# New planned durations, hand-over times and value-product pairing in the stream merge of a conv-attention-ffn kernel

## The chip, the cores and the metric

The kernel runs on one core of one Trainium2 chip. The metric is the device time of one execution in microseconds; the kernel before took 3795.69 us, the median of three runs that lie between 3791.31 and 3797.09 us.

## What is computed

The input is eight images of 128 channels and 32 x 32 pixels, so 1024 tokens each. Three layers follow one another, each an 8-head attention over the tokens of one image, heads 16 wide. Cut to what matters:

```python
# conv: group norm, softmax attention over all 1024 keys, projection
weight = softmax(einsum('bct,bcs->bts', q * scale, k * scale)); a = einsum('bts,bcs->bct', weight, v)
x = (x + proj(a)) / sqrt(2)
# attn: token layer norm, causal softmax attention
t = t + softmax(where(causal, -inf, q @ k.T / 4)) @ v @ w_proj.T + b_proj
# ffn: token layer norm, three-tap token convolution, attention over the 16 best keys of each query
_, idx = top_k(logits, 16); out = softmax(q * scale @ k[idx].T) @ v[idx]
t = t + out @ wo_w.T + wo_b
```

There are 3 x 8 x 8 = 192 heads, 64 of each kind.

## The kernel before

A head is worked in eight query tiles and eight key tiles of 128 tokens. First, TensorE fills a query-by-key score tile (`score_tile`, matmul L1174, causal mask L1177) into one of two PSUM buffers. VectorE reads it. For conv and attn heads it takes one row maximum (`tile_max`, L1092). For ffn heads it takes four passes that find the 16 best keys: `a` (eight best, L1096) and `b` (drop them, L1103) read the score buffer, `c` and `d` (L1107, L1111) work on an SBUF copy; ScalarE turns that copy into a mask (L952). The buffer is free after `b`, or after the maximum. The negated maxima are transposed (`max_rows`, L1183) and copied into the q stack (`maxrow`, L957).

Then TensorE computes the transposed scores in blocks of 512 queries (`score_block`, L1200; for ffn four mask matmuls more, L1206; for attn a mask, L1203) into two PSUM banks, ScalarE takes the exponential of each (`exps`, L947) into a ring of four key tiles, and TensorE multiplies a finished key tile by the values (`values`, L1219): for each of its four column groups of 17 columns two matmuls, eight instructions, accumulated in one PSUM bank over the eight key tiles. After the last one ScalarE copies the result out (`head_done`, L964) and TensorE turns it (`turn`, L1226). Between heads stand each layer's epilogue (`transpose_mix`, `project`) and prologue (norm, with `centre`, `variance` L1253 and `scale`; then q, k, v).

Time is planned in steps, one key tile of one head each: step s is key tile s mod 8 of head s div 8. `ORDER` fixes the heads: 14 conv, 8 attn, 8 conv, then mixed groups that settle into ffn, attn, conv; when conv and then attn run out, ffn heads are left. `ITEMS` gives each piece of work a due step. `merge` (its own scheduling loop, from L435) writes the order of each engine's queue, which the chip then follows strictly. For each engine it holds several streams (blocks, fills, values, prologue and so on). It looks at the head of every stream whose needs are already placed, computes the earliest planned start t, and takes the one with the least t + 0.05 x due step (`EAGER`). The engine whose choice starts first places it. A piece is planned to hold its engine for `LASTS` or `length`, and others may use its result after that plus 0.06 us. Nothing of the planned times reaches the chip, only the orders and which buffer each fill uses; the waits are semaphores. With `PAIRS` (False before) the values of an even key tile also need, in the plan, the exponentials of the next odd one. In `values` itself the wait stays on its own key tile.

Of the kernel before, what the change touches and what calls it, by code (L numbers as in the profile page):

```python
# [14 lines left out]
TILES = T // P  # L15
# [31 lines left out]
LAG = 2  # L47
# [5 lines left out]
def halves(layer, j):  # L53

    if layer != "attn":
        return [(0, 0), (1, 0)]
    if j < TILES // 2:
        return [(0, P * j), (1, 0)]
    return [(1, P * j - HALF)]
# [15 lines left out]
def all_heads():  # L75
    out, exps, rank, done = [], 0, {"x": 0, "ffn": 0}, dict.fromkeys(LAYERS, 0)
    for kind in ORDER:
        at = done[kind]
        if at < HEADS * IMAGES:
            of = kind if kind == "ffn" else "x"  # L80
            out.append(Head(len(out), kind, at // HEADS, at % HEADS, exps, rank[of]))
            exps += exps_before(kind, TILES)
            rank[of] += 1
            done[kind] += 1
    assert len(out) == len(LAYERS) * HEADS * IMAGES
    return out


HEAD = all_heads()
N = len(HEAD)  # L90
# [178 lines left out]
def turn_step(g):  # L269
    return TILES * (g + 1) + 2  # L270
# [88 lines left out]
for _b in HEAD:  # L359
# [7 lines left out]
    "pe": [(s + 0.1 + 0.3 * n, "block", HEAD[s // TILES], s % TILES, n)  # L367
           for s in range(TILES * N) for n in range(len(halves(HEAD[s // TILES].kind, s % TILES)))]
    + [(fill, "tile", HEAD[g], u, 0) for (g, u), (_, _, fill) in PLANNED.items()]
    + [(s + LAG + 0.8, "values", HEAD[s // TILES], s % TILES, 0) for s in range(TILES * N)]  # L370
    + [(turn_step(b.g) + 0.95, "turn", b, 0, 0) for b in HEAD]
    + [(max_step(b.g) + 0.95, "max_rows", b, 0, 0) for b in HEAD],
    "act": [(s + 0.35 + 0.3 * n, "exps", HEAD[s // TILES], s % TILES, n)
# [12 lines left out]
    + [(16 * (i - 1), "load", i, 0, 0) for i in range(1, IMAGES)],  # L386
}
LASTS = {
    "block": 0.22, "tile": 0.44, "values": 0.46, "turn": 0.4, "max_rows": 0.5, "transpose_mix": 1.0, "project": 0.9,
    "centre": 0.9, "variance": 0.4, "scale": 0.9, "group": 0.1, "project_q": 0.9, "project_k": 0.9, "project_v": 1.1,  # L390
    "exps": 0.57, "mask": 1.06, "copy": 1.06, "head_done": 0.4, "rows_out": 0.3, "maxrow": 1.02, "mix_out": 0.6,
    "residual": 0.65, "group_out": 1.2, "centred_out": 1.2, "variance_out": 0.2, "scale_out": 0.6, "convolve_own": 3.4,
    "q_out": 0.65, "k_out": 0.65, "v_out": 0.6, "q_upper": 1.06, "k_upper": 1.06, "q_middle": 1.06, "k_middle": 1.06,
    "a": 1.22, "b": 1.29, "c": 1.22, "d": 1.29, "fold": 0.9, "channel_moments": 1.9, "group_variance": 0.5, "group_scale": 0.5,
    "invert": 1.65, "normalise": 0.45, "negate": 1.3, "halve": 2.6, "residual_added": 1.27, "convolve_others": 4.3,
    "variance_eps": 0.2, "rsqrt": 1.65, "gn_rsqrt": 0.6, "diagonals": 1.9, "rescale": 1.27, "q_rest": 2.13, "q_lower": 2.13,
    "k_rest": 2.13, "k_lower": 2.13, "fetch": 0.12, "store_q": 0.2, "store_k": 0.2, "store": 0.1, "load": 0.1,
}
LATE = {"fetch": 3.2, "store_q": 4.0, "store_k": 4.0, "load": 3.0, "store": 3.0}

NEEDS = {
# [21 lines left out]


EAGER = 0.05
PAIRS = False
X_HEADS = [b for b in HEAD if b.kind != "ffn"]
EXPS = [("exps", b.g, j, n) for b in HEAD for j in range(TILES) for n in range(len(halves(b.kind, j)))]
COPY_LIST = [(b, u) for begin, _, b, name, u in PASSES if name == "copy"]
# [5 lines left out]
def merge():  # L435

    streams = {}
    for engine, items in ITEMS.items():
        for item in items + STEPS[engine]:
            at, name, of, u, n = item  # L440
# [15 lines left out]
    free = dict.fromkeys(lists, 0.0)  # L456
    done, order = {}, {e: [] for e in lists}
    buffers, buffer_of, out = [("start", None), ("start", None)], {}, {}
    prologue_order = sorted(PROLOGUES.values(), key=lambda c: c.order)
    emptied = [None]  # L460
    done["start"] = 0.0

    def key(name, of, u, n=0):
        if name == "block" or name == "exps":
            return name, of.g, u, n
        if isinstance(of, Chain):
            return name, of.kind, of.image, u or 0
        return name, of.g if isinstance(of, Head) else of, u

    def needs(name, of, u, n):  # L470
# [39 lines left out]
        if name == "values":  # L510
            last = u | 1 if PAIRS else u
            out = [key("exps", of, last, len(halves(of.kind, last)) - 1)]
# [51 lines left out]

    def length(name, of, u, n):
        if name == "block":
            return 0.22 if of.kind == "conv" else 0.44 if of.kind == "ffn" else 0.26 - 0.05 * (u % 4) * (n == 0)
        if name == "exps":
            return 0.57 if of.kind != "attn" or (u < 4 and n) else 0.2 + 0.09 * (4 - u % 4)
        if name == "tile":  # L570
            return 0.45 if of.kind != "attn" else 0.15 + 0.05 * u
        if name == "values":
            return 0.54 if of.kind != "attn" else 0.14 + 0.04 * (TILES - u)
        if name == "max":
            return 1.15 if of.kind == "conv" else 0.08 + 0.143 * (u + 1)
        return LASTS[name]

    def start(engine, item):
        at, name, of, u, n = item
        t = free[engine]  # L580
        if name in EMPTIED_BY and emptied[0] is not None:
            if emptied[0] not in done:
                return None
            t = max(t, done[emptied[0]] + 0.06)
        for k in needs(name, of, u, n):
            if k not in done:
                return None
            t = max(t, done[k] + 0.06)
        return t

    left = sum(len(v) for lists_ in lists.values() for v in lists_)
# [1 line left out]
    while left:  # L593
        best = None
        for e in lists:
            for i, stream in enumerate(lists[e]):
                if place[e][i] < len(stream):
                    item = stream[place[e][i]]
                    t = start(e, item)
                    if t is not None:  # L600
                        score = (t + EAGER * item[0], t)
                        if e not in choice or score < choice[e][0]:
                            choice[e] = (score, i, item, t)
        assert choice, [(e, lists[e][i][place[e][i]][1:2]) for e in lists for i in range(len(lists[e])) if place[e][i] < len(lists[e][i])]
        e = min(choice, key=lambda e: choice[e][3])
        _, i, item, t = choice[e]
        choice.clear()
        at, name, of, u, n = item
        place[e][i] += 1
        left -= 1  # L610
        free[e] = t + length(name, of, u, n)
        k = key(name, of, u, n)
        done[k] = free[e] + LATE.get(name, 0.0)
        order[e].append(item[1:])
        if name in EMPTIED_BY:
            emptied[0] = key(EMPTIED_BY[name], of, u)
        if name == "tile":
            b = min((done.get(k, 1e9), i) for i, (k, _) in enumerate(buffers))[1]
            out[of.g, u] = (b, buffers[b][1])
            user = "b" if of.kind == "ffn" else "copy" if (of.g, u) in COPY_NUMBER else "max"  # L620
            buffers[b] = (key(user, of, u), (of, u))
    return order, out, free


ORDERS, BUFFER, _ = merge()
TENSOR_ORDER, SCALAR_ORDER, VECTOR_ORDER, POOL_ORDER, SYNC_ORDER = (ORDERS[e] for e in ("pe", "act", "dve", "pool", "sp"))

# [724 lines left out]
```

## Time and profile before

| | |
|---|---|
| median of three runs | 3795.69 us (3791.31 to 3797.09) |
| profiled execution, its own time | 3789.72 us |
| its span, first to last instruction | 3787.8 us |
| busy PE, DVE, ACT, POOL | 84%, 89%, 68%, 24% of the span |
| mean granted TensorE clock | 0.892 |

PE is TensorE, DVE VectorE, ACT ScalarE, POOL GpSimd. The profiled execution lies 6 us under the median. A busy share is an average over the whole span; what bounds the kernel changes in the course of it, so busy time is read by stretch.

### The profile page before, as it was taken

What the parts mean: (1) busy time and instruction counts of PE and PEld (TensorE: products, weight loads), DVE (VectorE), ACT (ScalarE), POOL (GpSimd) and SP (SyncE); (2) the same over time, 40 slices, a digit from 0 to 9 for tenths busy, and PEclk for the clock granted to TensorE, in tenths of its full rate; (3) what the DMA queues carried; (4) which work ended last, traced back from release to release, by engine and by line L of the source; (5) the groups of instructions that cost most, each with busy time, mean ns of one, the idle gap of its engine ahead of it and who ended that gap; (6) DMA issues with size and microseconds to landing.
All of it is one profiled execution on the core that took longest, in us unless ns stands there. A gap on an engine that the chain in (4) does not pass through costs nothing. (4 is left out here: it accounts for less than half of the span.)

```text
span 3787.8 us, 67730 instructions
## 1 busy us (share of the span) xinstructions
PE 3179.5 (84%) x26260; PEld 1367.0 (36%) x26260; DVE 3378.5 (89%) x4183; ACT 2587.2 (68%) x4385; POOL 905.2 (24%) x1198
## 2 busy tenths in 40 slices
PE   6999988998898888988889988888888777776564
PEld 2334333443344333433334433443334333332222
DVE  5756699999999999999999899999999899989996
ACT  4887776886677866777667766677667665565454
POOL 1242421431123311232113321133112321121001
PEclk9999999998899998999989989998889887767676
DMA  4121130210001210111001111011000110010000
GB/s 141 43 97 35 42 103 24 93 59 22 27 18 59 88 32 22 55 55 55 27 22 59 55 52 32 18 59 55 28 23 21 47 56 26 9 51 19 5 1 6
DMA packets 76302, 165.00 MB, mean 44 GB/s; under 512 B 8912, under 2 KB 9168, under 8 KB 75984
## 3 DMA queue, kind: packets, MB, share of 16 engines
q1 hardware_dynamic: 75264, 159.42, 12.5%
q8 instruction: 210, 3.44, 0.4%
q10 hardware_dynamic: 720, 1.25, 0.1%
q14 instruction: 108, 0.88, 0.1%
HBM read 80.94 MB, written 79.69 MB: 42 GB/s over the span
## 5 line engine op out<-in xcount | busy, mean ns | idle before, releaser
L947 ACT ACTIVATE p_exp<-score_t 128x512 f32<-128x512 f32 (+3 forms) x2816 | 1510.0, 569 | 518.5 <-PE score_t L1206 314.1
L1200 PE MATMUL score_t<-qstack,kstack 98*128 98x512 bf16 (+3 forms) x2816 | 1052.3, 392 | 163.5 <-issue 87.6
L1092 DVE TENSOR_REDUCE rowmax<-score 128x1 f32<-128x1024 f32 (+7 forms) x1024 | 1000.5, 980 | 203.3 <-PE score L1174 130.1
L1174 PE MATMUL score<-kstack,qstack 96*128 96x512 bf16 (+3 forms) x2816 | 900.3, 404 | 244.9 <-DVE picked L1103 146.3
L1219 PE MATMUL o_acc<-p_exp,v 128*17 128x256 f32 (+3 forms) x12288 | 862.4, 359 | 11.9 <-ACT p_exp L947 8.6
L1096 DVE MAX8 best<-score 128x8 f32<-128x1024 f32 x512 | 627.3, 1225 | 108.3 <-PE score L1174 107.0
L952 ACT ACTIVATE unpicked<-picked 128x1024 bf16<-128x1024 f32 x512 | 538.6, 1053 | 239.7 <-DVE picked L1111 238.7
L852 POOL TENSOR_TENSOR inv_sum<-rows,neg_one 128x8 f32<-128x8 f32 x192 | 318.4, 1658 | 1570.8 <-ACT rows L970 1570.8
L1107 DVE MAX8 next_best<-picked 128x8 f32<-128x1024 f32 x512 | 622.3, 1215 | 0.0
L1103 DVE MATCH_REPLACE8 picked<-best,score 128x1024 f32<-128x1024 f32 x512 | 621.5, 1214 | 0.3 <-issue 0.3
L1111 DVE MATCH_REPLACE8 picked<-next_best,picked 128x1024 f32<-128x1024 f32 x512 | 618.5, 1208 | 0.0
L1200 PEld LDWEIGHTS score_t<-qstack,kstack 98*128 98x128 bf16 x2816 | 277.6, 100 | 748.5 <-ACT p_exp L947 391.6
L1174 PEld LDWEIGHTS score<-kstack,qstack 96*128 96x128 bf16 x2816 | 230.9, 102 | 600.3 <-issue 288.1
L1206 PE MATMUL score_t<-cb,unpicked 128*128 128x128 bf16 x4096 | 436.8, 233 | 0.0
L1206 PEld LDWEIGHTS score_t<-cb,unpicked 128*128 128x128 bf16 x4096 | 348.2, 105 | 197.5 <-issue 69.2
L1219 PEld LDWEIGHTS o_acc<-p_exp,v 128*17 128x17 f32 x12288 | 215.5, 96 | 371.7 <-issue 243.5
L957 ACT ACTIVATE qstack<-side 2x1024 bf16<-2x1024 bf16 x192 | 195.3, 1017 | 143.5 <-PE side L1183 141.3
L1183 PE MATMUL side<-cb,negmax 128*2 128x128 bf16 x1536 | 137.6, 242 | 52.4 <-POOL negmax L882 30.2
L1183 PEld LDWEIGHTS side<-cb,negmax 128*2 128x2 bf16 x1536 | 100.2, 92 | 125.7 <-issue 69.8
L876 POOL TENSOR_SCALAR neg_top<-best 128x8 f32<-128x8 f32 x64 | 15.7, 246 | 458.3 <-DVE best L1096 458.0
L1177 PE MATMUL score<-cb 128*128 128x128 bf16 x512 | 118.7, 232 | 0.0
L1226 PE MATMUL side<-cf,head_out 128*128 128x128 f32 x384 | 79.1, 288 | 44.8 <-ACT head_out L964 38.7
(98 smaller groups left out, 2019.6 us busy)
## 6 DMA issues: line engine op xcount, KB each, us to landing
qstack<-q_rows SPq DMA_DIRECT2D x192, 192.0 KB, 2.6
kstack<-k_rows SPq DMA_DIRECT2D x192, 192.0 KB, 2.8
q_rows<-qparts SPq DMA_DIRECT2D x24, 768.0 KB, 3.5
k_rows<-kparts SPq DMA_DIRECT2D x24, 768.0 KB, 3.3
q_rows<-qparts SPq DMA_DIRECT2D x24, 512.0 KB, 4.5
k_rows<-kparts SPq DMA_DIRECT2D x24, 512.0 KB, 4.2
q_rows<-qparts SPq DMA_DIRECT2D x24, 256.0 KB, 4.6
k_rows<-kparts SPq DMA_DIRECT2D x24, 256.0 KB, 4.4
```

The lines of the kernel that those rows point to most:

```text
L852: nc.gpsimd.tensor_tensor(inv_sum[:, b.g % 2, :], rows[:, b.g % 2, :, D], neg_one[:], ALU.pow).then_inc(inv_ready, 1)
L947: nc.scalar.activation(p_exp[:, s % RING, half * HALF + lo:(half + 1) * HALF], score_t[:, u % 2, lo:HALF], ACT.Exp, scale=SCALE[b.kind]).t ...
L952: nc.scalar.activation(unpicked[:, b.rank % 2, u, :], picked[:, u % 2, :], ACT.Relu, bias=1.0, scale=1e-38)\
L1092: nc.vector.reduce_max(rowmax[:, b.rank % 4, u:u + 1], flat[BUFFER[b.g, u][0]][:, 0:w], AX_X).then_inc(x_used, 1)
L1096: nc.vector.max(best[:, b.rank % 2, u, :], flat[BUFFER[b.g, u][0]]).then_inc(first_best, 1)
L1103: nc.vector.match_replace(picked[:, u % 2, :], best[:, b.rank % 2, u, :], flat[BUFFER[b.g, u][0]], REMOVED).then_inc(f_used, 1)
L1107: nc.vector.max(next_best[:, u % 2, :], picked[:, u % 2, :]).then_inc(second_best, 1)
L1111: nc.vector.match_replace(picked[:, u % 2, :], next_best[:, u % 2, :], picked[:, u % 2, :], REMOVED)\
L1174: ins = nc.tensor.matmul(dst[:, half, 0:w], q, kstack[0:ROWS, to, half * HALF:half * HALF + w], start=True, stop=not masked)
L1200: ins = nc.tensor.matmul(dst[:, lo:HALF], k, qstack[0:ROWS_M, to, half * HALF + lo:(half + 1) * HALF], start=True, stop=not (diagonal or b ...
L1206: ins = nc.tensor.matmul(dst[:, i * P:(i + 1) * P], unpicked[:, b.rank % 2, 4 * half + i, j * P:(j + 1) * P], mask_ident, start=False, sto ...
L1219: ins = nc.tensor.matmul(o_acc[c * RUN:c * RUN + D + 1, first * RUN:OW], v[:, b.n, b.image % 2, j, b.head, :], p_runs[:, s % RING, first:T ...
```

## The change

Only the planning code changes; no instruction is added, removed or altered in shape. Value products of an even key tile get the due step of the odd one that follows, and `PAIRS` is set. The planned durations get new values. The 0.06 us of hand-over becomes a figure for each engine that produces (`AFTER`), added where the result is made available.

```diff
-    + [(s + LAG + 0.8, "values", HEAD[s // TILES], s % TILES, 0) for s in range(TILES * N)]
+    + [((s | 1) + LAG + 0.8 + 0.01 * (s % 2), "values", HEAD[s // TILES], s % TILES, 0) for s in range(TILES * N)]
...
 LASTS = {
-    "block": 0.22, "tile": 0.44, "values": 0.46, "turn": 0.4, "max_rows": 0.5, "transpose_mix": 1.0, "project": 0.9,
-    "centre": 0.9, "variance": 0.4, "scale": 0.9, "group": 0.1, "project_q": 0.9, "project_k": 0.9, "project_v": 1.1,
-    "exps": 0.57, "mask": 1.06, "copy": 1.06, "head_done": 0.4, "rows_out": 0.3, "maxrow": 1.02, "mix_out": 0.6,
...
-    "a": 1.22, "b": 1.29, "c": 1.22, "d": 1.29, "fold": 0.9, "channel_moments": 1.9, "group_variance": 0.5, "group_scale": 0.5,
...
+    "turn": 0.29, "max_rows": 0.56, "transpose_mix": 0.51, "project": 0.98, "centre": 0.98, "variance": 1.8, "scale": 0.98,
+    "group": 0.1, "project_q": 0.95, "project_k": 0.95, "project_v": 1.02,
+    "mask": 0.95, "copy": 0.95, "head_done": 0.28, "rows_out": 0.18, "maxrow": 1.04, "mix_out": 0.49, "residual": 0.57,
...
+    "a": 1.14, "b": 1.2, "c": 1.14, "d": 1.2, "fold": 0.9, "channel_moments": 2.0, "group_variance": 0.5, "group_scale": 0.7,
...
 }
+
+AFTER = {"pe": 0.27, "act": 0.19, "dve": 0.18, "pool": 0.14, "sp": 0.1}
...
-PAIRS = False
+PAIRS = True
...
         if name == "block":
-            return 0.22 if of.kind == "conv" else 0.44 if of.kind == "ffn" else 0.26 - 0.05 * (u % 4) * (n == 0)
+            return 0.25 if of.kind == "conv" else 0.48 if of.kind == "ffn" else 0.22
         if name == "exps":
-            return 0.57 if of.kind != "attn" or (u < 4 and n) else 0.2 + 0.09 * (4 - u % 4)
+            return 0.49 if of.kind != "attn" or (u < 4 and n) else 0.02 + 0.118 * (4 - u % 4)
         if name == "tile":
-            return 0.45 if of.kind != "attn" else 0.15 + 0.05 * u
+            return 0.46 if of.kind != "attn" else (0.18, 0.22, 0.26, 0.27, 0.35, 0.4, 0.44, 0.5)[u]
         if name == "values":
-            return 0.54 if of.kind != "attn" else 0.14 + 0.04 * (TILES - u)
+            return 0.51 if of.kind != "attn" else 0.06 + 0.5 * (TILES - u) / TILES
         if name == "max":
-            return 1.15 if of.kind == "conv" else 0.08 + 0.143 * (u + 1)
+            return 1.13 if of.kind == "conv" else 0.06 + 0.133 * (u + 1)
...
-            t = max(t, done[k] + 0.06)
+            t = max(t, done[k])
...
-        done[k] = free[e] + LATE.get(name, 0.0)
+        done[k] = free[e] + LATE.get(name, AFTER[e])
```

## Rows read from the trace of the kernel before

**Rows 1.** The page: busy us of each engine, share of the span, instructions.

```profile
PE 3179.5 (84%) x26260; PEld 1367.0 (36%) x26260; DVE 3378.5 (89%) x4183; ACT 2587.2 (68%) x4385; POOL 905.2 (24%) x1198
```

**Rows 2.** Busy us by stretch: PE, PEld, DVE, ACT, POOL; clock, DMA share, GB/s.

```profile
100.00:447.00 347.00, 344.39 (x2868) 134.71 (x2869) 215.47 (x212) 269.22 (x501) 117.97 (x156) 0.99 0.18 59
...
1000.00:2000.00 1000.00, 877.20 (x7366) 379.02 (x7364) 941.94 (x1171) 719.57 (x1225) 242.39 (x328) 0.92 0.13 42
...
3000.00:3300.00 300.00, 227.97 (x2001) 103.46 (x2002) 288.64 (x376) 186.98 (x309) 51.30 (x76) 0.80 0.09 29
```

**Rows 3.** DVE's waits, 447 to 3755 us: releaser, us in total, times, longest.

```profile
DVE best L1096 <- PE score L1174: 107.0, 132, 2.7
...
DVE rowmax L1092 <- PE score L1177: 29.3, 40, 3.6
DVE rowmax L1092 <- PE score L1174: 19.9, 36, 1.8
```

**Rows 4.** DVE timeline inside an ffn head: start, us, instruction.

```profile
2045.51 1.22 DVE L1096 MAX8 best<-score 128x8 f32<-128x1024 f32 x1
2046.65 1.21 DVE L1092 TENSOR_REDUCE rowmax<-score 128x1 f32<-128x1024 f32 x1
2047.77 1.22 DVE L1107 MAX8 next_best<-picked 128x8 f32<-128x1024 f32 x1
2048.91 0.07 DVE L1103 MATCH_VALUE_LOAD picked<-best,score 128x8 f32 x1
...
2050.09 1.21 DVE L1092 TENSOR_REDUCE rowmax<-score 128x1 f32<-128x1024 f32 x1
```

**Rows 5.** Timeline of PE and ACT where a norm's `variance` stands ahead of blocks.

```profile
2088.64 1.92 PE L1253 MATMUL side<-cf,squared 128*128 128x2 f32 x16 [0.83 <-ACT squared L1003]
...
2090.42 0.38 PE L1200 MATMUL score_t<-qstack,kstack 98*128 98x512 bf16 x1
...
2091.12 1.08 ACT L947 ACTIVATE p_exp<-score_t 128x512 f32<-128x512 f32 x2 [0.35 <-PE score_t L1206]
...
2091.77 0.61 PE L1200 MATMUL score_t<-qstack,kstack 98*128 98x512 bf16 x1 [0.31 <-ACT p_exp L947]
```

**Rows 6.** Timeline of PE and DVE where an ffn head's blocks begin.

```profile
1421.05 1.20 DVE L1092 TENSOR_REDUCE rowmax<-score 128x1 f32<-128x1024 f32 x1
1421.18 0.59 PE L1200 MATMUL score_t<-qstack,kstack 98*128 98x512 bf16 x1 [1.70 <-issue]
...
1422.94 0.61 PE L1200 MATMUL score_t<-qstack,kstack 98*128 98x512 bf16 x1
...
1423.77 1.06 PE L1174 MATMUL score<-kstack,qstack 96*128 96x512 bf16 x2
...
1424.87 1.23 DVE L1096 MAX8 best<-score 128x8 f32<-128x1024 f32 x1 [1.42 <-PE score L1174]
```

**Rows 7.** DVE timeline: first and last of 23 such waits of 1.41 to 1.48.

```profile
874.99 1.23 DVE L1096 MAX8 best<-score 128x8 f32<-128x1024 f32 x1 [1.42 <-PE score L1174]
...
2818.72 1.23 DVE L1096 MAX8 best<-score 128x8 f32<-128x1024 f32 x1 [1.42 <-PE score L1174]
```

**Rows 8.** PE timeline: one value product between blocks; two in a row.

```profile
139.98 0.38 PE L1200 MATMUL score_t<-qstack,kstack 98*128 98x512 bf16 x1
140.29 0.63 PE L1219 MATMUL o_acc<-p_exp,v 128*17 128x256 f32 x8
140.85 0.39 PE L1200 MATMUL score_t<-qstack,kstack 98*128 98x512 bf16 x1
141.08 0.60 PE L1174 MATMUL score<-kstack,qstack 96*128 96x512 bf16 x2
...
2047.23 1.06 PE L1219 MATMUL o_acc<-p_exp,v 128*17 128x256 f32 x16
2048.22 0.39 PE L1200 MATMUL score_t<-qstack,kstack 98*128 98x512 bf16 x1
```

**Rows 9.** Groups of instructions, 100 to 447 us: the value products.

```profile
L1219 PE MATMUL o_acc<-p_exp,v 128*17 128x256 f32 (+7 forms) x1575 | 113.7, 359 | 0.0
```

More of the change, by code:

```diff
@@ L388 @@
 LASTS = {
-    "block": 0.22, "tile": 0.44, "values": 0.46, "turn": 0.4, "max_rows": 0.5, "transpose_mix": 1.0, "project": 0.9,
-    "centre": 0.9, "variance": 0.4, "scale": 0.9, "group": 0.1, "project_q": 0.9, "project_k": 0.9, "project_v": 1.1,
-    "exps": 0.57, "mask": 1.06, "copy": 1.06, "head_done": 0.4, "rows_out": 0.3, "maxrow": 1.02, "mix_out": 0.6,
-    "residual": 0.65, "group_out": 1.2, "centred_out": 1.2, "variance_out": 0.2, "scale_out": 0.6, "convolve_own": 3.4,
-    "q_out": 0.65, "k_out": 0.65, "v_out": 0.6, "q_upper": 1.06, "k_upper": 1.06, "q_middle": 1.06, "k_middle": 1.06,
-    "a": 1.22, "b": 1.29, "c": 1.22, "d": 1.29, "fold": 0.9, "channel_moments": 1.9, "group_variance": 0.5, "group_scale": 0.5,
-    "invert": 1.65, "normalise": 0.45, "negate": 1.3, "halve": 2.6, "residual_added": 1.27, "convolve_others": 4.3,
-    "variance_eps": 0.2, "rsqrt": 1.65, "gn_rsqrt": 0.6, "diagonals": 1.9, "rescale": 1.27, "q_rest": 2.13, "q_lower": 2.13,
-    "k_rest": 2.13, "k_lower": 2.13, "fetch": 0.12, "store_q": 0.2, "store_k": 0.2, "store": 0.1, "load": 0.1,
+    "turn": 0.29, "max_rows": 0.56, "transpose_mix": 0.51, "project": 0.98, "centre": 0.98, "variance": 1.8, "scale": 0.98,
+    "group": 0.1, "project_q": 0.95, "project_k": 0.95, "project_v": 1.02,
+    "mask": 0.95, "copy": 0.95, "head_done": 0.28, "rows_out": 0.18, "maxrow": 1.04, "mix_out": 0.49, "residual": 0.57,
+    "group_out": 1.1, "centred_out": 0.98, "variance_out": 0.15, "scale_out": 0.49, "convolve_own": 3.2, "q_out": 0.57,
+    "k_out": 0.57, "v_out": 0.49, "q_upper": 0.95, "k_upper": 0.95, "q_middle": 0.95, "k_middle": 0.95,
+    "a": 1.14, "b": 1.2, "c": 1.14, "d": 1.2, "fold": 0.9, "channel_moments": 2.0, "group_variance": 0.5, "group_scale": 0.7,
+    "invert": 1.8, "normalise": 0.37, "negate": 0.95, "halve": 2.6, "residual_added": 1.23, "convolve_others": 4.9,
+    "variance_eps": 0.33, "rsqrt": 1.75, "gn_rsqrt": 0.6, "diagonals": 1.9, "rescale": 1.24, "q_rest": 2.1, "q_lower": 2.1,
+    "k_rest": 2.1, "k_lower": 2.1, "fetch": 0.12, "store_q": 0.2, "store_k": 0.2, "store": 0.1, "load": 0.1,
 }
+AFTER = {"pe": 0.27, "act": 0.19, "dve": 0.18, "pool": 0.14, "sp": 0.1}
 LATE = {"fetch": 3.2, "store_q": 4.0, "store_k": 4.0, "load": 3.0, "store": 3.0}
@@ L583, in start @@
                 return None
-            t = max(t, done[emptied[0]] + 0.06)
+            t = max(t, done[emptied[0]])
         for k in needs(name, of, u, n):
```

## The prediction

> **What bounds the kernel now.** I read the page first: DVE has the largest busy share, 89%, PE 84% [rows 1]. An average hides where DVE could be faster, so the next view is busy time by stretch [rows 2]. From 100 to 447 us PE is busy 344.4 of 347 us and DVE only 215.5: TensorE is the bound, with conv and attn heads alone. From 447 us, where the first ffn pass starts, DVE is busy 94% (1000 to 2000) and 96% (3000 to 3300), PE less. From there VectorE is the bound. No instruction of it changes, so only its waits can shrink. The view of who waits for whom, over 447 to 3755 us, shows them [rows 3]: 107.0 + 29.3 + 19.9 = 156 us in which DVE waited for a score tile that TensorE had not filled. That is the purse for a better order; some 21 us more can lie in the first stretch (below). DVE's last pass ends near 3755 us; the 33 us of tail behind it are one head's blocks, exponentials and epilogue in sequence, whose instructions stay: I cost it at nothing, give or take 2.
>
> **Planned durations of VectorE.** Spacings in the timeline [rows 4] give `a` 1.14 us (2045.51 to 2046.65), a maximum 1.12, `c` 1.14, `b` with its value load 1.18 (2048.91 to 2050.09). The old plan has 1.22, 1.15, 1.22 and 1.29, the new one 1.14, 1.13, 1.14 and 1.20. Taking `d` like `b`, a query tile of an ffn head is planned at 5.02, takes 4.64 and is now planned at 4.68. Over 512 tiles (64 heads by 8) the old plan lets VectorE run 0.38 x 512 = 195 us behind the chip. Fills that the plan held early enough come late on the chip. This error goes.
>
> **Hand-overs.** In [rows 5] a block pair's first exponential starts 2091.12 - 2090.42 = 0.70 us after its block; the old plan says 0.44 + 0.06 = 0.50, the new one 0.48 + 0.27 = 0.75. From that exponential to the next block on its bank it is 0.65; old 0.57 + 0.06 = 0.63, new 0.49 + 0.19 = 0.68. So a block that waits for its bank is planned 0.30 us later than before, and in the gap the merge can place something ready. On an engine that takes its queue strictly in order, this is the point of the change.
>
> **Where it shows: the third block of an ffn head.** The maximum that frees the buffer ends at 1422.25; the third block starts at 1422.94, once its bank is free, with mask matmuls behind it; the fill starts only at 1423.77, and DVE waits 1.42 us for it [rows 6]. The same wait comes 23 times [rows 7], 23 x 1.42 = 33 us. By the old durations, counted from the first block, the third block can start at 0.44 + 0.06 + 0.57 + 0.06 = 1.13. The fill can start when `a` and the maximum are through: the mask that releases the first block costs 1.06 + 2 x 0.06 = 1.18 after `d`, and 1.22 + 1.15 + 0.06 - 1.18 = 1.25. The fill's due step is about two steps lower, worth 0.10 us, and the block wins by 0.02. By the new ones the block can start at 0.48 + 0.27 + 0.49 + 0.19 = 1.43 and the fill at 1.14 + 1.13 + 0.18 - (0.18 + 0.95 + 0.19) = 1.13: the fill wins clearly. It would start when the second block is issued, about 1422.85, some 0.9 us earlier. I take 0.85 x 23 = **-20**; bounds 0, if another piece takes the slot, and -33. Late next is the fill for the maximum that follows, with 0.3 to 0.5 us of wait as now.
>
> **Variance.** The plan had 0.4 us; it takes 2090.42 - 2088.64 = 1.78 [rows 5], now 1.8. Blocks queued right behind it and ahead of a fill: DVE waits up to 2.7 us [rows 3]. I find four of this length, one of them behind the blocks of [rows 5]; -1.3 each, since the third block ahead of the fill goes too: **-5**; bounds 0 and -11.
>
> **The other fills.** 156 - 33 - 11 = 112 us remain. The mean wait of the three rows is 156/208 = 0.75 us [rows 3], two or three times the hand-over error of 0.30. A better plan can remove part, but TensorE mostly does other needed work meanwhile. I take a quarter, **-28**; bounds -56, a half, and +28, since every order changes and new waits can appear as easily as old ones go.
>
> **Pairs, the price.** A value product alone holds TensorE 0.56 us, two in a row 0.99 [rows 8]. A fill that comes behind a second one is 0.43 us later. On some 208 fills DVE has no slack now; if one in eight stands behind a pair, 26 x 0.43 = **+11**; bounds 0 and, for all those fills, +89. Head end: both last products now follow the last exponential, so `head_done` comes up to 0.5 us later; the next head's first product needs four more exponentials in the plan (4 x 0.49 = 1.96 us), which cover 0.43 and the copy. If that cover goes, 0.5 us on TensorE per head is hidden again wherever DVE is the bound.
>
> **Pairs, the gain.** It counts in the first stretch, where TensorE is the bound. Alone, a product costs 0.56 plus a lead of 0.31 - 0.23 = 0.08 after a block, 0.64 in all; the second of two in a row adds 0.43: 0.21 saved a pair [rows 8]. There 1575 / 8 = 197 products run [rows 9], 98 pairs, 21 us at most. But will they be in a row? Following the merge's rule in a conv head with everything else ready: a bank is free 0.27 + 0.49 + 0.19 = 0.95 us after its block. The run becomes block, fill, block, fill, block, value, block, value: after the third block the fourth is not ready for 0.24 us, so a value goes; by then the block is overdue with the lower due step, so it goes ahead of the second value. One block stands between, and both leads are paid. Only after a long piece of a prologue, with both banks free, do two come in a row. I take a third: **-7**; bounds 0 and -21. Later PE's saved time is not on the path.
>
> **Sum.** -20 - 5 - 28 + 11 - 7 = -49 against the profiled execution's 3789.7 us gives 3741; the median of the runs lies 6 above it: **3747 us**.
>
> **Rivals.** *The waits go further* (chance 0.15). All 23 waits, all four of variance, half of the other fills, every pair in a row: -33 - 11 - 56 - 21 = -121, 3675 us. For it: the errors put right are of the size of the waits. Against: a fill cannot start before its buffer is free, and the greedy choice does not look ahead for DVE.
>
> *The order hardly changes where it matters* (0.13). The pairs are broken up as worked out, the fills stay where due steps put them: 3785 to 3800 us, about 3792. For it: due steps still rank whatever is ready, and 23 equal waits show how regular the pattern is. Against: the 0.30 us and 195 us are large beside the 0.02 that decided the third block.
>
> *Value pairs stand in front of fills* (0.16), the slower side. Place: TensorE's queue in DVE's bound stretch. Price 0.43 us per fill without slack. It cancels the gains of 60 us (20 + 5 + 28 + 7) at 60 / 0.43 = 140 fills, of some 1300 after 447 us (512 for ffn heads, and the 1024 maxima of the other heads less about 220 before); at 230 it costs 99 - 60 = +39, **3835 us**. For it: with only two buffers, 208 fills already come too late. Against: the hand run above puts a block, not a second product, behind a product.
>
> *TensorE at half clock* (0.06). The fill of [rows 6] ran at the lower level of its clock, after a wait of 1.70 us: two matmuls busy 1.06 us, against 0.60 at full clock [rows 8]. If better packing turns into longer idle stretches and three more fills in each of the 42 ffn heads that share their groups with conv heads run so, 42 x 3 x 0.46 = +58, or +9 in sum: 3805 us. Against it: from 3000 to 3300 the granted clock is 0.80, from 1000 to 2000 it is 0.92, and DVE is busier in the former [rows 2]. The Trainium skill, TensorE: Matmul & The Clock Gate, section "Why this matters for your kernels", advises against idle gaps between bursts of matmuls because the clock falls back to half; by that rule a plan that frees TensorE pays part of it back. The trace shows the lower clock, but no larger wait of DVE with it.
>
> **How the numbers follow.** The forecast has 0.50, with 3715 to 3775 as its own range, and the rivals 0.15, 0.13, 0.16 and 0.06. About 0.2%, 8 us, is what a measurement of this kernel can tell from no change. Faster: 0.48 of the forecast, 0.15, and 0.02 of the unchanged order, 0.65. Slower: 0.16, 0.04 of the clock's and 0.02, 0.22. Same: 0.13. The range reaches into both outer cases until about one in ten is left out at either end: 3685 to 3815 us.
>
> **What would show it.** In the changed profile: DVE's wait for fills after 447 us falls from 156 to about 115 us; the 1.42 us waits are mostly gone, with the fill ahead of the third block; the 2.7 us waits too; the first `a` comes 5 to 10 us earlier; products in a row stay a minority. I am wrong if fill waits stay or grow, if the first `a` moves by more than 20 us, or if DVE gets a new wait, for masks say, or a longer tail.

## The result, and the profile after

The changed kernel takes 3642.51 us (median of four runs, 3635.51 to 3644.96) against 3796.06 us before: a ratio of 0.9595, 95% interval 0.9578 to 0.9611, 154 us less. Forecast were 3747 us and 3685 to 3815: the sign was right, the size three times too small.

The page after: span and busy time of each engine.

```profile
span 3633.6 us, 67730 instructions
...
PE 3061.4 (84%) x26260; PEld 1391.2 (38%) x26260; DVE 3356.9 (92%) x4183; ACT 2566.6 (71%) x4385; POOL 901.6 (25%) x1198
```

The instruction counts are those of [rows 1]. Busy time by stretch in the profile after, columns as in [rows 2]:

```profile
100.00:433.00 333.00, 329.36 (x2835) 139.65 (x2835) 207.82 (x208) 263.49 (x496) 113.54 (x151) 0.99 0.19 62
...
1000.00:2000.00 1000.00, 879.93 (x7724) 406.53 (x7722) 975.24 (x1218) 747.40 (x1288) 260.89 (x344) 0.95 0.14 46
...
3000.00:3300.00 300.00, 217.03 (x1746) 101.24 (x1744) 293.47 (x380) 179.61 (x284) 56.69 (x75) 0.77 0.09 29
```

The two regimes are the same as before. TensorE is busy 99% of the first stretch; after it VectorE is busy 97.5% (1000 to 2000) where it was 94.2%. VectorE's waits from the first ffn pass to its last instruction, profile after:

```profile
DVE best L1098 <- PE score L1176: 27.1, 47, 1.7
DVE rowmax L1094 <- PE score L1176: 21.6, 25, 1.3
DVE rowmax L1094 <- PE score L1179: 13.1, 23, 1.9
DVE picked L1105 <- ACT unpicked L954: 7.6, 10, 2.4
```

Waits for fills fell from 156.2 us [rows 3] to 27.1 + 21.6 + 13.1 = 61.8 us. Waits for ScalarE's masks, which the prediction left out, fell from 33.8 us (41 times; the line between those of [rows 3]) to 7.6 us. The 154.2 us of span divide so:

| where | before | after | difference, us |
|---|---|---|---|
| start to the first ffn pass | 446.9 | 433.3 | -13.6 |
| VectorE's waits for fills | 156.0 | 60.4 | -95.6 |
| VectorE's waits for masks | 33.8 | 7.6 | -26.2 |
| rest of VectorE's bound stretch | 3117.5 | 3099.4 | -18.1 |
| tail after VectorE's last pass | 33.6 | 32.9 | -0.7 |

The fourth row is the span of the stretch (446.9 to 3754.2 before, 433.3 to 3600.7 after) less the waits. The wait right in front of the first ffn pass, 0.2 us before and 1.4 after, is part of the 156.2 and 61.8 but lies ahead of the stretch; here it stands in the first row.

**The third block of an ffn head**, the place of [rows 6], in the timeline after:

```profile
1421.38 1.21 DVE L1094 TENSOR_REDUCE rowmax<-score 128x1 f32<-128x1024 f32 x1
1421.51 0.58 PE L1202 MATMUL score_t<-qstack,kstack 98*128 98x512 bf16 x1 [1.72 <-issue]
...
1423.17 1.06 PE L1176 MATMUL score<-kstack,qstack 96*128 96x512 bf16 x2
...
1424.03 0.63 PE L1202 MATMUL score_t<-qstack,kstack 98*128 98x512 bf16 x1
1424.27 1.23 DVE L1098 MAX8 best<-score 128x8 f32<-128x1024 f32 x1 [0.48 <-PE score L1176]
```

The fill (1423.17) stands ahead of the third block (1424.03), and VectorE waits 0.48 us where it waited 1.42. That is the 0.9 us that the durations gave by hand. It is so throughout: behind the third block stood 19 of VectorE's waits before, 26.9 us in all (the view of [rows 7] has 27 waits of 1.41 to 1.48 us and not 23; the other 8 stand behind other work), and the same 19 passes wait 5.8 us after. In TensorE's order, which the trace follows, the fill now stands ahead of the third block in 57 of the 64 ffn heads; before, in 19 heads.

**The masks.** Timeline before, in the stretch of ffn heads alone: `d` of the first query tile, its mask on ScalarE, and `b` of the third tile, which needs the mask's buffer.

```profile
3603.03 1.21 DVE L1111 MATCH_REPLACE8 picked<-next_best,picked 128x1024 f32<-128x1024 f32 x1
...
3606.94 1.05 ACT L952 ACTIVATE unpicked<-picked 128x1024 bf16<-128x1024 f32 x1
...
3608.09 0.09 DVE L1103 MATCH_VALUE_LOAD picked<-best,score 128x8 f32 x1 [1.59 <-ACT unpicked L952]
```

The same three in the profile after:

```profile
3456.72 1.21 DVE L1113 MATCH_REPLACE8 picked<-next_best,picked 128x1024 f32<-128x1024 f32 x1
...
3458.44 1.05 ACT L954 ACTIVATE unpicked<-picked 128x1024 bf16<-128x1024 f32 x1
...
3460.12 0.07 DVE L1105 MATCH_VALUE_LOAD picked<-best,score 128x8 f32 x1
```

Before, the mask starts 3606.94 - 3604.24 = 2.70 us after `d` has ended, because ScalarE's queue holds exponentials ahead of it; after, it is 0.51 us, and `b` does not wait. Nothing about the mask changed but its place in ScalarE's queue.

**Who waits for whom** turned round. The same lines over 434 to 3570 us, before and after (a line shows the waiting instruction, its releaser, us in total, times, longest; PEld is TensorE's weight load, with which a fill begins):

```profile
ACT unpicked L952 <- DVE picked L1111: 174.1, 106, 4.6
PEld score L1174 <- DVE rowmax L1092: 112.1, 152, 3.0
```

```profile
ACT unpicked L954 <- DVE picked L1113: 239.2, 225, 4.4
PEld score L1176 <- DVE rowmax L1094: 258.9, 381, 2.7
```

ScalarE's masks now wait for VectorE 225 times instead of 106, fills for a maximum 381 times instead of 152. Work that VectorE needs is queued early and stands waiting for it, instead of the reverse.

### The profile page after: what moved, and what is told of

Read it like the earlier page. It is cut to its first block, busy times and chain, and to the rows that moved or that the text cites. A ratio compares the mean times of both kernels' runs of the same rounds, so it can differ in the third digit from the quotient of the medians.

```text
span 3633.6 us, 67730 instructions
## 1 busy us (share of the span) xinstructions
PE 3061.4 (84%) x26260; PEld 1391.2 (38%) x26260; DVE 3356.9 (92%) x4183; ACT 2566.6 (71%) x4385; POOL 901.6 (25%) x1198
## 3 DMA queue, kind: packets, MB, share of 16 engines
q1 hardware_dynamic: 75264, 159.42, 13.1%
## 4 chain that ended last, share of the span: by engine, by line
DVE 54%; PE 29%; issue 9%; ACT 5%; DMA 1%; POOL 1%; SPq 0%; POOLq 0%; ACTq 0%; DVEq 0%
DVE picked L1105 12%; DVE picked L1113 12%; DVE best L1098 11%; DVE rowmax L1094 10%; DVE next_best L1109 9%; PE score_t L1202 7%; PE score L1176 7%; PE o_acc L1221 6%; PE score_t L1208 3%; ACT p_exp L949 2%; PE side L1282 1%; PE side L1241 1%; PE side L1294 1%; ACT unpicked L954 1%; DMA k_rows<-kparts 1%
## 5 line engine op out<-in xcount | busy, mean ns | idle before, releaser
L1202 PE MATMUL score_t<-qstack,kstack 98*128 98x512 bf16 (+3 forms) x2816 | 1041.6, 390 | 172.4 <-issue 88.9
L1176 PE MATMUL score<-kstack,qstack 96*128 96x512 bf16 (+3 forms) x2816 | 876.6, 394 | 281.4 <-DVE rowmax L1094 156.0
L1221 PE MATMUL o_acc<-p_exp,v 128*17 128x256 f32 (+3 forms) x12288 | 803.6, 359 | 0.2 <-issue 0.2
L1098 DVE MAX8 best<-score 128x8 f32<-128x1024 f32 x512 | 626.5, 1224 | 27.7 <-PE score L1176 27.1
L1176 PEld LDWEIGHTS score<-kstack,qstack 96*128 96x128 bf16 x2816 | 220.3, 101 | 667.2 <-DVE rowmax L1094 271.7
L1208 PE MATMUL score_t<-cb,unpicked 128*128 128x128 bf16 x4096 | 437.9, 234 | 0.0
L1221 PEld LDWEIGHTS o_acc<-p_exp,v 128*17 128x17 f32 x12288 | 247.2, 97 | 311.3 <-issue 178.0
L1185 PE MATMUL side<-cb,negmax 128*2 128x128 bf16 x1536 | 127.5, 231 | 41.0 <-POOL negmax L884 35.4
L1185 PEld LDWEIGHTS side<-cb,negmax 128*2 128x2 bf16 x1536 | 91.4, 88 | 107.3 <-issue 81.1
L878 POOL TENSOR_SCALAR neg_top<-rowmax 128x8 f32<-128x8 f32 x128 | 30.2, 236 | 400.1 <-DVE rowmax L1094 399.1
L1205 PE MATMUL score_t<-cb 128*128 128x128 bf16 x512 | 111.8, 222 | 0.0
```

Source lines behind the costliest of these rows:

```text
L1098: nc.vector.max(best[:, b.rank % 2, u, :], flat[BUFFER[b.g, u][0]]).then_inc(first_best, 1)
L1176: ins = nc.tensor.matmul(dst[:, half, 0:w], q, kstack[0:ROWS, to, half * HALF:half * HALF + w], start=True, stop=not masked)
L1202: ins = nc.tensor.matmul(dst[:, lo:HALF], k, qstack[0:ROWS_M, to, half * HALF + lo:(half + 1) * HALF], start=True, stop=not (diagonal or b ...
L1208: ins = nc.tensor.matmul(dst[:, i * P:(i + 1) * P], unpicked[:, b.rank % 2, 4 * half + i, j * P:(j + 1) * P], mask_ident, start=False, sto ...
L1221: ins = nc.tensor.matmul(o_acc[c * RUN:c * RUN + D + 1, first * RUN:OW], v[:, b.n, b.image % 2, j, b.head, :], p_runs[:, s % RING, first:T ...
```

## The experiments

Two theories at first. T: the planned figures (durations and hand-overs) made the gain. P: pairs did, by TensorE's time. All ratios are to the kernel before, run on the same chip. Fill and mask waits are VectorE's, from its first ffn pass (with the wait in front of that pass) to its last instruction.

| run | median us | ratio (95%) | fill waits | mask waits | first ffn pass at |
|---|---|---|---|---|---|
| before | 3796.1 | 1 | 156.2 | 33.8 | 446.9 |
| the change | 3642.5 | 0.9595 (0.9578 to 0.9611) | 61.8 | 7.6 | 433.3 |
| e1 pairs only | 3766.8 | 0.9944 (0.9929 to 0.9958) | 138.5 | 36.6 | 439.4 |
| e2 figures only | 3653.4 | 0.9647 (0.9631 to 0.9663) | 72.2 | 5.6 | 438.8 |
| e3 hand-overs only | 3699.8 | 0.9766 (0.9751 to 0.9780) | 95.8 | 22.1 | 437.9 |
| e4 durations only | 3698.3 | 0.9763 (0.9748 to 0.9777) | 87.2 | 23.3 | 447.2 |
| e5 VectorE's durations only | 3684.1 | 0.9725 (0.9710 to 0.9739) | 78.7 | 21.2 | 444.2 |
| e6 change, VectorE's durations old | 3691.2 | 0.9743 (0.9729 to 0.9758) | 93.7 | 19.5 | 433.4 |
| e7 change, VectorE 8% fast | 3613.7 | 0.9534 (0.9518 to 0.9550) | 52.7 | 1.4 | 434.5 |
| e8 before, other order | 3787.8 | 0.9997 (0.9988 to 1.0007) | 157.2 | 34.4 | 447.0 |
| e9 change, pairs in a row | 3614.3 | 0.9540 (0.9525 to 0.9555) | 56.6 | 0.4 | 426.4 |
| e10 change, variance at 0.4 | 3668.7 | 0.9679 (0.9660 to 0.9698) | 78.7 | 19.2 | 434.7 |
| e11 change, hand-overs doubled | 3603.3 | 0.9509 (0.9492 to 0.9526) | 34.8 | 5.6 | 433.3 |
| e12 change, other order | 3641.2 | 0.9609 (0.9594 to 0.9624) | 66.8 | 5.8 | 435.2 |
| e13 change, VectorE 16% fast | 3641.5 | 0.9605 (0.9583 to 0.9628) | 73.7 | 1.7 | 434.7 |
| e14 doubled, VectorE old | 3604.9 | 0.9507 (0.9481 to 0.9533) | 34.1 | 4.5 | 435.5 |
| e15 PE and ACT doubled | 3620.1 | 0.9542 (0.9516 to 0.9568) | 50.4 | 2.3 | 433.8 |
| e16 doubled, in a row | 3605.9 | 0.9510 (0.9488 to 0.9531) | 39.5 | 2.5 | 429.2 |
| e17 before, hand-overs doubled | 3632.1 | 0.9562 (0.9534 to 0.9589) | 62.7 | 4.3 | 439.9 |
| e18 all three | 3633.7 | 0.9569 (0.9546 to 0.9592) | 74.7 | 1.6 | 426.2 |

All these kernels compute the whole reference; they differ in the planning code alone.

### Pairs or figures

Only the pairing (e1):

```diff
-    + [(s + LAG + 0.8, "values", HEAD[s // TILES], s % TILES, 0) for s in range(TILES * N)]
+    + [((s | 1) + LAG + 0.8 + 0.01 * (s % 2), "values", HEAD[s // TILES], s % TILES, 0) for s in range(TILES * N)]
...
-PAIRS = False
+PAIRS = True
```

> Only the pairing: new due step of the value products and the pairing flag, old durations and old 0.06 us hand-overs. Theory P (TensorE's time was the limit behind the late fills, and products in a row save it): about 3700 us, fill waits of VectorE after the first ffn pass down from 156 to below 90 us. Theory T (the planned figures were the cause): no more than the first stretch gains, 3780 to 3800 us, fill waits near 156 us or above.

e2 is the change with these lines put back.

> Only the figures: new durations and hand-overs, value products with their old due steps and unpaired. Theory T: 3640 to 3690 us, fill waits near 61 us. Theory P: about 3740 to 3760 us, what the prediction's terms give without pairs, with fill waits above 100 us and the first ffn pass still near 447 us.

Pairs alone are worth 0.56% of 3789, 21 us; figures alone 134 us. On top of the figures the pairs are worth 0.9647 - 0.9595 = 0.52%, 20 us. T holds, P falls as the main cause; the pairs' share is small and the same with or without the figures. e1 lies 13 us under the range that T gave: the pairs' gain reaches past the first stretch, as fill waits fell too (156.2 to 138.5). Whether TensorE's saved time did that or the new order is not separated: against the blocks, 504 of the 1536 fills stand at another place in e1's queue than before.

### Hand-overs or durations

```diff
+AFTER = {"pe": 0.27, "act": 0.19, "dve": 0.18, "pool": 0.14, "sp": 0.1}
...
-        done[k] = free[e] + LATE.get(name, 0.0)
+        done[k] = free[e] + LATE.get(name, AFTER[e])
```

> Old durations, new hand-overs by engine, no pairs. If latency was the error that mattered (a block planned 0.3 us too early), 3720 to 3760 us with the fill ahead of an ffn head's third block; if VectorE's durations mattered, 3780 us or more, since durations and hand-overs now both stretch the plan.

e4 has the new durations and the old 0.06 us.

> New durations, old hand-overs of 0.06 us, no pairs. If VectorE planned 8% slow was the error that mattered, 3720 to 3760 us; if latency mattered, slower than before, up to 3850 us, since the plan now leaves hand-overs out altogether and fills and blocks are planned still earlier than the chip has them.

Each alone gives about 90 us, together 134: part of the gain can be had either way, and they are not two errors that cancel. They do not lift the same waits. The 19 third-block waits fall from 26.9 to 8.2 us with the hand-overs alone and stay at 26.7 with the durations alone; in TensorE's order the fill stands ahead of the third block in 61 heads in e3 and in 15 in e4. The prediction's working comes out so with either set of figures (block at 1.47 and fill at 1.12 us in e3, 1.09 and 1.26 in e4). So the hand-overs move the third block behind the fill, and the 90 us of e4 come without that. Neither lost, as one theory each expected, and both came out 20 us better than the other expected. Only the hand-overs move the first ffn pass (446.9 to 437.9); the durations leave it (447.2).

### VectorE's durations

Of the durations, only VectorE's (e5):

```diff
-    "a": 1.22, "b": 1.29, "c": 1.22, "d": 1.29,
+    "a": 1.14, "b": 1.2, "c": 1.14, "d": 1.2,
...
-            return 1.15 if of.kind == "conv" else 0.08 + 0.143 * (u + 1)
+            return 1.13 if of.kind == "conv" else 0.06 + 0.133 * (u + 1)
```

> The kernel before with nothing new but VectorE's planned durations (a, b, c, d and the maxima). Theory V (VectorE planned 8% slow puts everything that follows it, fills and masks, too late in the other queues): about 3700 us, as with all durations new (3698), VectorE's waits for masks down from 34 to near 24 us. Theory E (each engine's durations count, VectorE's no more than the rest): 3740 to 3775 us.

e6 is the change with these put back.

> The changed kernel with VectorE's old durations. Theory V: about 3690 to 3700 us, the durations' gain of some 55 to 90 us lost again. Theory E: 3650 to 3670 us.

Theory V (VectorE's pace in the plan decides) holds: four figures and one line give 104 us, more than all durations together (90). Taken out of the change they cost 0.9743 - 0.9595 = 1.48%, 56 us. VectorE's waits in e5:

```profile
DVE best L1096 <- PE score L1174: 30.2, 38, 1.9
DVE rowmax L1092 <- PE score L1174: 25.5, 38, 1.3
DVE rowmax L1092 <- PE score L1177: 23.0, 39, 2.4
DVE picked L1103 <- ACT unpicked L952: 21.2, 24, 3.5
```

The waits before `a` fell from 107.0 [rows 3] to 30.2 us, with nothing new in the plan but how soon VectorE is through.

### True, or only early

VectorE planned 8% faster than it is (e7):

```diff
-    "a": 1.14, "b": 1.2, "c": 1.14, "d": 1.2,
+    "a": 1.05, "b": 1.11, "c": 1.05, "d": 1.11,
...
-            return 1.13 if of.kind == "conv" else 0.06 + 0.133 * (u + 1)
+            return 1.04 if of.kind == "conv" else 0.06 + 0.122 * (u + 1)
```

> The changed kernel with VectorE planned 8% faster than measured (a and c 1.05, b and d 1.11, conv maximum 1.04). If what counts is that the plan is true, the error is now as large the other way and 20 to 60 us of the gain go: 3660 to 3700 us. If what counts is only that fills and masks are queued early, the time stays or falls: 3615 to 3645 us.

All hand-overs doubled (e11):

```diff
-AFTER = {"pe": 0.27, "act": 0.19, "dve": 0.18, "pool": 0.14, "sp": 0.1}
+AFTER = {"pe": 0.54, "act": 0.38, "dve": 0.36, "pool": 0.28, "sp": 0.2}
```

> The changed kernel with every engine's hand-over doubled (0.54, 0.38, 0.36, 0.28, 0.2). If truth of the plan counts, slower by 20 to 60 us: 3655 to 3695 us. If long hand-overs help because ready work is put ahead of blocks that wait, the same or faster: 3610 to 3645 us.

Both untrue plans beat the true one, by 23 us and 33 us, and both came out below the ranges given. I had thought of the change as putting errors right; that part of my theory fell. Going on to 16% (`a` and `c` 0.96, `b` and `d` 1.01, conv maximum 0.95):

> The changed kernel with VectorE planned 16% faster than measured (a and c 0.96, b and d 1.01, conv maximum 0.95). If early queueing of what VectorE waits for is all that counts, 3590 to 3615 us, at or under the 8% case. If there is a best error between, it turns: 3620 to 3660 us.

It turns: the fill waits are 73.7 us again, 3641.5 us, no better than the change, though mask waits stay at 1.7. So early is better only up to a point; between 8% and 16% the gain is given back. Then the old, slow VectorE with doubled hand-overs:

> The changed kernel with VectorE's old durations and every hand-over doubled. If doubled hand-overs act by themselves (work that is ready goes ahead of blocks that wait), they make up for a slow VectorE: 3620 to 3650 us. If VectorE's pace in the plan decides, 3670 to 3700 us, as with the old durations alone.

3604.9 us, as fast as e11 and under the range given. Doubled hand-overs do not need VectorE's pace to be right; they act by themselves. Only TensorE's and ScalarE's doubled:

> The changed kernel with the hand-overs of TensorE and ScalarE doubled (0.54 and 0.38), the others as changed. If the loop of block and exponential is what doubled hand-overs stretch to good effect, about 3600 to 3612 us, all of their gain; if VectorE's and GpSimd's share matters, 3620 to 3640 us.

They give 20 of the 33 us; the rest needs the others. Without any new duration and without pairs (e17):

> The kernel before with hand-overs of 0.54, 0.38, 0.36, 0.28 and 0.2 us and nothing else new. If long planned hand-overs suffice: 3615 to 3650 us, less only the pairs' 20 us; if they need the new durations: at or above the 3700 us of the single hand-overs.

The kernel before, with long hand-overs and nothing else, runs at the change's time: 0.9562 (0.9534 to 0.9589) beside 0.9595 (0.9578 to 0.9611). Its waits of VectorE, over 430 to 3605 us (2.8 us of the third line lie ahead of the first ffn pass):

```profile
DVE rowmax L1093 <- PE score L1178: 27.6, 37, 4.6
DVE best L1097 <- PE score L1175: 23.0, 36, 2.9
DVE rowmax L1093 <- PE score L1175: 14.9, 17, 2.3
DVE picked L1104 <- ACT unpicked L953: 4.3, 10, 1.0
```

How a long hand-over does it can be seen in e11, in the two lines shown above for before and after (434 to 3570 us again):

```profile
ACT unpicked L954 <- DVE picked L1113: 335.1, 321, 3.6
PEld score L1176 <- DVE rowmax L1094: 275.7, 395, 2.3
```

321 masks wait for VectorE, against 225 after and 106 before. A plan that holds a block's exponential, or an exponential's bank, back for longer finds VectorE's consumers startable first and queues them ahead. The queue is strict, so they then stand there waiting, and ScalarE and TensorE have the time. The orders themselves, which the traces follow, show the shift. Against before, a fill stands on average 2.0 blocks further forward in TensorE's queue after the change and a mask 2.2 exponentials further forward in ScalarE's; in e11 it is 3.8 and 4.2, in e13, where it turned, 4.9 and 5.8. That this shift is the whole reason remains argued: fills stand 1.8 blocks forward in e2 and in e3 alike, and these take 3653 and 3700 us; 4.4 forward in e17 and 4.5 in e16, with 3632 and 3606 us.

### Variance, pairs in a row, chance

The variance step back at 0.4 us (e10):

```diff
-    "variance": 1.8,
+    "variance": 0.4,
```

> The changed kernel with the planned duration of the variance step back at 0.4 us (it takes 1.78). If its error made the four waits of 2.7 us, they return in part: 3640 to 3650 us. If the hand-overs alone move the third block behind the fill, nothing returns: 3632 to 3642 us.

This one figure is worth 0.9679 - 0.9595 = 0.84%, 32 us, more than either expectation. The four waits of 2.7 us do not return, however: the four passes that had them wait for nothing in e10, as after. VectorE's waits in e10:

```profile
DVE best L1098 <- PE score L1176: 39.7, 51, 4.3
DVE rowmax L1094 <- PE score L1176: 23.7, 31, 1.3
DVE picked L1105 <- ACT unpicked L954: 19.2, 19, 2.2
```

The 0.4 us was untrue the harmful way, too short: `best` waits 12.6 us more for fills than after, and `b` 11.6 us more for masks. Of these, 8.1 us are four waits of 2.0 us in the same four heads that had the long waits before.

Every pair in a row (e9):

```diff
+                    if e == "pe" and held and held != item[1:4]:
+                        continue
...
+        if e == "pe":
+            held = (name, of, u + 1) if name == "values" and not u % 2 else None
```

> The changed kernel with the merge made to place the odd value product directly behind the even one, so that all 768 pairs stand in a row and not 414. At 0.21 us a pair, 354 more pairs free 74 us of TensorE. If TensorE's time still limits the fills, 10 to 25 us faster than the change, 3610 to 3630 us, most of it ahead of the first ffn pass; if a second product in front of a fill now costs more, slower, 3640 to 3670 us.

3614.3 us, 0.55% or 21 us faster than the change, and 6.9 us of it lies ahead of the first ffn pass. The expectation had most of the gain there; a third is. Whatever a second product in front of a fill costs, it is less than the rest brings. TensorE in e9, two products and the next block:

```profile
133.19 1.06 PE L1226 MATMUL o_acc<-p_exp,v 128*17 128x256 f32 x16
134.18 0.60 PE L1207 MATMUL score_t<-qstack,kstack 98*128 98x512 bf16 x2
```

The change itself, in the same conv head:

```profile
135.10 0.63 PE L1221 MATMUL o_acc<-p_exp,v 128*17 128x256 f32 x8
135.66 0.39 PE L1202 MATMUL score_t<-qstack,kstack 98*128 98x512 bf16 x1
135.98 0.63 PE L1221 MATMUL o_acc<-p_exp,v 128*17 128x256 f32 x8
136.53 0.39 PE L1202 MATMUL score_t<-qstack,kstack 98*128 98x512 bf16 x1
```

Here the run worked out stands in the trace: value, block, value, 1.43 us from the first product to the second block. For the same three pieces e9 takes 0.99 us and a block.

Is any of this chance? Two kernels have the weight of due steps at 0.052 for 0.050, one from the kernel before (e8), one from the change (e12).

> The kernel before with the weight of due steps at 0.052 for 0.050: a shuffle of the orders that corrects nothing. It measures what any new order is worth by itself. If orders differ by chance by tens of us, anywhere from 3740 to 3840 us, and the pairs' 21 us would be within it; if the shape of the plan decides, 3780 to 3800 us.

> The changed kernel with the weight of due steps at 0.052: what chance is worth around the changed plan. 3630 to 3650 us if the plan's shape decides, up to 30 us either way if single orders do.

They lie 0.03% and 0.14% from the kernels they came from. An order shuffled this little is worth nothing by itself. It is a mild shuffle: against the blocks, 104 of the 1536 fills stand elsewhere in e8 than before, in the change 1094. What chance does in a larger shuffle was not measured; the 90 to 190 us of the main runs are far above these two, the pairs' 20 us rest on two runs that agree (e1, e2).

Joined: doubled hand-overs with pairs in a row (e16), and with VectorE 8% fast too (e18).

> Doubled hand-overs and every pair in a row. The two gains, 32 and 21 us, act on different stretches in part (pairs ahead of the first ffn pass, 7 us), so some of them add: 3580 to 3597 us. If both lift the same waits, 3598 to 3606 us.

> The changed kernel with VectorE planned 8% fast, hand-overs doubled and pairs in a row. If each lifts waits that the others leave: under 3597 us. If the waits that are left are those of a two-buffer queue, no better than doubled hand-overs alone: 3598 to 3615 us.

Neither adds. e16 has its first ffn pass 4.1 us earlier than e11 and loses it again later; e18 is 0.6%, 23 us, slower than e11, with fill waits of 74.7 us. e18 lies outside both ranges given. The edits push the same way, and together they seem to go past the turn that e13 showed: in e18's orders a fill stands 5.7 blocks and a mask 6.4 exponentials further forward than before, more than in any other run. The best is e11, 3603.3 us, 0.9595 - 0.9509 = 0.86% or 33 us under the change, with e14 and e16 beside it.

## Why the prediction was wrong

- **What bounds the kernel: right**, in both stretches, and unchanged after. **The purse lacked two entries.** It held 156 us of waits for fills and left out the 33.8 us of waits for masks, in the next line of the same view. 26.2 of them went. A step that failed: VectorE's being planned 8% slow was followed into TensorE's queue only, and it sits in every queue that serves VectorE (put right alone, in e5, it brings mask waits from 33.8 to 21.2). And "only its waits can shrink" left out 18.1 us that the waits cost beyond their length (last section).
- **VectorE's durations: the mechanism right, its size wrong.** The 195 us were worked out and then given no term; they went into "the other fills" at a quarter. Put right alone, these durations are worth 104 us (e5). They are not the only way to that gain, as e17 has it without them.
- **The third block: the mechanism right,** and shown by e3 against e4. -20 forecast; the 19 waits fell by 21.1 us. The size is partly luck: 23 waits were counted where there are 19, and 0.85 us taken from each where 1.1 went.
- **The variance: mis-sized, and for the wrong waits.** -5 forecast for four long waits. All four, 10.8 us, are gone after, but also in e10 with the old 0.4 us, and in e5, so this figure was not needed to lift them. It is worth 32 us all the same (e10), in mask waits (11.6 us) and in other fills; by which moves in the queues stays open.
- **The other fills: mis-sized,** and the largest miss. This is the step that failed most: taking a quarter. Forecast -28 of 112. All fill waits fell by 95.6; the third block's are 21.1 of that and the four long ones 10.8, so 63.7 is theirs, more than half of them and beyond the bound of -56. The reason given, that a better plan removes only an error of 0.30 us from waits of 0.75, looked at hand-overs one at a time, and not at a plan in which VectorE falls behind by 0.38 us with every tile.
- **Pairs, the price: wrong.** +11 forecast; no run gets slower by pairs (e1, e2, e9). **The gain ahead of the first ffn pass: right by luck,** -7 forecast, 7.5 us measured (446.9 to 439.4 in e1). A third of the pairs was to stand in a row, at 0.21 us each; of the 107 pairs ahead of the first ffn fill 59 do in e1 and 1 before, so each brought some 0.13. That pairs bring nothing afterwards was wrong: of their 21 us, some 13 come later.
- **The first ffn pass** was forecast 5 to 10 us earlier by pairs; it was 13.6, since hand-overs alone bring 9 (e3), for which there was no term. Products in a row did not stay a minority: 414 of the 768 pairs stand in a row after.
- **The rivals.** The one nearest, that the waits go further, was given 3675 us; it lacked the masks. Slower by pairs in front of fills is refuted by the time. So is half clock as a cost: the mean granted clock rose from 0.892 to 0.915, and where it fell, from 0.80 to 0.77 at 3000 to 3300 us, VectorE is busier than before (293.5 us for 288.6). Nor does the higher clock account for the gain by itself: e7 and e9 have 0.913 at 3614 us, e13 has 0.932 at 3642.
- **The tail at nothing: right,** 33.6 to 32.9.

Put together: that a plan with longer hand-overs puts fills ahead of blocks that wait was the forecast's, and the third block shows it. That the figures help by being true was the forecast's too, and e7, e11 and e17 refute it. Of the 154.2 us the sum lacks 105.2: 35.7 in the other fills, 26.2 in the masks, 18.1 beyond the waits' length, 11 paid for pairs, 6.6 ahead of the first ffn pass and 7.6 in the rest.

## What to carry to other kernels

Where one engine bounds a kernel and strict queues are ordered by a plan, follow an error in that engine's planned speed into every queue that feeds or empties it, not only the one with the largest wait. Errors are not even: with the old hand-overs, to plan the bounding engine late costs much (104 us); from the true plan, to plan it somewhat early gains a little (23 us), and too early gives it back (16%). With doubled hand-overs the late plan costs nothing (e14), so it is the order that counts and not the truth of the figure. Read who waits for whom both ways: a good order shows the helpers waiting for the bound engine.

## What the runs showed of the hardware

A wait of VectorE costs more than its length. With waits 121.8 us shorter, VectorE's bound stretch lost another 18.1 us, and its busy time there fell from 3111.5 to 3095.5 us with the same 3910 instructions. Timeline after, inside ffn heads: `a` followed by `c` of another tile, and `a` followed by its own `b`.

```profile
3457.85 1.22 DVE L1098 MAX8 best<-score 128x8 f32<-128x1024 f32 x1
3458.99 1.21 DVE L1109 MAX8 next_best<-picked 128x8 f32<-128x1024 f32 x1
...
3488.21 1.22 DVE L1098 MAX8 best<-score 128x8 f32<-128x1024 f32 x1
3489.47 0.09 DVE L1105 MATCH_VALUE_LOAD picked<-best,score 128x8 f32 x1
```

An instruction that waits for nothing starts 0.08 us before the one ahead of it has ended (1.14 us after a start that lasts 1.22); one that needs the result starts 0.04 us after the end, 1.26. Any wait loses that overlap. Over the stretch the overlaps add up: 3546 of them with 219.8 us before, 3717 with 236.1 after. That is 16.3 of the 18.1 us; the rest is gaps of at most 0.15 us, too short to count as waits, which fell from 5.7 to 3.9 us. The Trainium skill, VectorE: DVE Perf Modes, section "The DRAIN you can't avoid", measured that eight copies take the same time with a semaphore after each as with one after the last. Here the spacing with a dependence is 0.12 us longer than without, and the measurement decides.
